# Plane copies of paired blocks on ScalarE, home tiles reloaded one by one, two down products between the seventh and fifth products

## The diff under test

- The split and join copies of the paired blocks (`pair_split`, `pair_join`) run on ScalarE; before, VectorE ran them. For the second pair each step comes one chunk later.
- The first two attention tiles of the first pair are split into parts in the fourth block's chunk 9, and the first home tile block (`home4`) is the buffer of the normalised tiles, reloaded tile by tile once a tile's low part is made. The plan of the first pair begins with `D9` and puts `+0`, `+1` ahead of `C9`.
- The low part of the operand `A22` is made by GpSimd, its high part ahead of the three sums on ScalarE.
- In the seven products, down tiles 0 and 1 of the chunk before stand after the seventh product instead of ahead of it.
- A pair's loads are issued in the other order, the next home block's at chunk 5.

```diff
-        homes = {0: (at("home4", 140, [P, T, D], F32), at("home5", 148, [P, T, D], F32)),
-                 1: (at("home6", 48, [P, T, D], F32), at("home7", 140, [P, T, D], F32))}
-        pair = [at("pair_a", 188, [P, T, D], F32), at("pair_b", 196, [P, T, D], F32)]
+        home4 = at("home4", 188, [P, T, D], F32)
+        homes = {0: (home4, at("home5", 148, [P, T, D], F32)),
+                 1: (at("home6", 48, [P, T, D], F32), at("home7", 188, [P, T, D], F32))}
+        pair = [at("pair_a", 140, [P, T, D], F32), at("pair_b", 196, [P, T, D], F32)]
+        def normed(q, i):
+            return home4 if q == 0 and i == 0 else pair[i]
...
-            ("x0 x1 H D9 A0 x2 D10 A1 x3 C9 +0 A2 +1 J1 x4 A3 +2 +3 La x5 D0 Sa A4 +4 J2 x6 A5 +5 R0 J3 x7 X0 X1 A6 +6 X2 X3 A7 +7 Lb D1 D3 "
+            ("D9 A0 x2 r2 D10 +0 A1 x3 r3 +1 J1 C9 A2 x4 H +2 A3 x5 +3 La D0 J2 Sa A4 +4 x6 A5 +5 R0 J3 x7 X0 X1 A6 +6 X2 X3 A7 +7 Lb D1 D3 "
...
# GpSimd, between
+                    if step == "Z":
+                        pool.wait_ge(x2_hi_done, operand_count(q, 4, True))
+                        low(op_lo[OP_A22][:], kept_b[:], op_hi[OP_A22][:]).then_inc(a22_lo_done, 1)
...
# ScalarE
+            def pair_split(q, i, t):
+                m = tile_count(q, i, t) - 3 * T
+                act.wait_ge(ln1_done, tile_count(q, i, t))
+                act.wait_ge(x_planes_stored, 16 * (m - 1))
+                act.copy(x_planes[:], normed(q, i)[:, t, :].bitcast(U16).rearrange("p (d h) -> p h d", h=2)).then_inc(x_split, 1)
+            def pair_join(q, i, t):
+                act.wait_ge(x_planes_turned[t % 2], 16 * ((tile_count(q, i, t) - 3 * T - 1) // 2 + 1))
+                act.copy(normed(q, i)[:, t, :].bitcast(U16).rearrange("p (k s h) -> p k h s", k=K, h=2),
+                         x_turned[t % 2][:].rearrange("p k (h s) -> p k h s", h=2)).then_inc(x_joined, 1)
+            def reload_tile(t):
+                act.wait_ge(xt_lo_done, attention_count(0, t))
+                act.dma_start(home4[:, t, :], xb_dram[4][:, t, :]).then_inc(x_tile_loaded[t], 16)
...
# ScalarE, gate_up_only
                     pair_steps(0, c)
+                    if c == C - 2:
+                        attention_high(0, 0)
+                        attention_high(0, 1)
+                    elif c == C - 1:
+                        reload_tile(0)
+                        reload_tile(1)
...
# TensorE, seven_products
                     product(s, 2, c)
                     if c:
-                        down_a_tile(s, c - 1, 0)
-                        down_a_tile(s, c - 1, 1)
                         pe.wait_ge(sum_made, sum_count(s, "up_a", c - 1))
...
                     product(s, 7, c)
+                    if c:
+                        down_a_tile(s, c - 1, 0)
+                        down_a_tile(s, c - 1, 1)
                     pe.wait_ge(p1_taken, C * s + c + 1)
...
# VectorE, gate_up_only
-                    pair_steps(0, c, ("norm", "spli", "join", "stat"))
+                    pair_steps(0, c, ("norm", "stat"))
...
+                    if c == C - 2:
+                        attention_low(0, 0)
+                        attention_low(0, 1)
```

More of the change, by code:

```diff
@@ L124, in preln_attention_ghost_ffn @@
         op_whole = [at(f"op_whole{i}", w_at[i] + 6, [P, 2, BT], F32) for i in range(7)]
-        kept_b = at("kept_b", 188, [P, 2, BT], F32)
+        kept_b = at("kept_b", 140, [P, 2, BT], F32)
         kept_a = at("kept_a", 180, [P, K, BT], F32)
@@ L279, in preln_attention_ghost_ffn @@
         b_kept = sem("b_kept")
+        a22_lo_done = sem("a22_lo_done")
         s_made = sem("s_made")
@@ L644, in preln_attention_ghost_ffn @@
         q_plan = [
-            ("x0 x1 H D9 A0 x2 D10 A1 x3 C9 +0 A2 +1 J1 x4 A3 +2 +3 La x5 D0 Sa A4 +4 J2 x6 A5 +5 R0 J3 x7 X0 X1 A6 +6 X2 X3 A7 +7 Lb D1 D3 "
+            ("D9 A0 x2 r2 D10 +0 A1 x3 r3 +1 J1 C9 A2 x4 H +2 A3 x5 +3 La D0 J2 Sa A4 +4 x6 A5 +5 R0 J3 x7 X0 X1 A6 +6 X2 X3 A7 +7 Lb D1 D3 "
              "Sb C10 D4 Z D6 R1 D7 W").split(),
-            ("A0 +0 x2 F Y A1 +1 x3 A2 +2 x4 A3 +3 La x5 D0 Sa A4 +4 x6 A5 +5 R0 x7 X0 X1 A6 +6 X2 X3 A7 +7 Lb D1 D2 Sb D3 D4 Z D5 R1 "
+            ("A0 +0 x2 F Y A1 +1 x3 A2 +2 x4 A3 +3 La x5 D0 Sa A4 +4 x6 A5 +5 R0 J3 x7 X0 X1 A6 +6 X2 X3 A7 +7 Lb D1 D2 Sb D3 D4 Z D5 R1 "
              "D6 D7 D8 D9 D10 W").split(),
@@ L652, in preln_attention_ghost_ffn @@
         Q_BANKS = [range(0, 4), range(0, 4), (5, 6, 7, 4)]
-        last_at = [188, 192, 196, 200, w_at[9], w_at[9] + 6, w_at[10], w_at[10] + 6] + early[:3]
+        last_at = [140, 144, 196, 200, w_at[9], w_at[9] + 6, w_at[10], w_at[10] + 6] + early[:3]
         h_slot_last = [(at(f"h_slot_last_hi{c}", kib, [P, BT], F32R), at(f"h_slot_last_lo{c}", kib + 2, [P, BT], F32R))
@@ L679, in turned2_count, with operand_count @@
             return K * (3 + 2 * q + i) + k + 1
-        def operand_count(q, i):
-            return K * 4 + 9 * q + i + 1
+        def operand_count(q, i, high=False):
+            return K * 4 + (9 if high else 8) * q + i + 1
         def split_tiles():
@@ L892, in load_pair @@
             def load_pair(q, i, n):
-                sp.dma_start(pair[i][:], xb_dram[n]).then_inc(x_loaded[i], 16)
+                sp.dma_start(normed(q, i)[:], xb_dram[n]).then_inc(x_loaded[i], 16)
             def load_home(q, i):
@@ L984, in _ @@
                 turn_tiles(0, c)
-            sp.wait_ge(xt_hi_done, attention_count(0, 0))
+            sp.wait_ge(attn_done, attention_count(0, 1))
             for i in range(2):
                 sp.wait_ge(hb_stored[i], 32 * len([k for k in KEPT if k % 2 == i]))
-            for c in KEPT[:4]:
+            for c in KEPT[:1]:
                 load_kept(0, c)
             turn_pair(0, [(1, T - 1)])
+            for c in KEPT[1:4]:
+                load_kept(0, c)
             sp.wait_ge(attn_done, attention_count(0, 7))
@@ L998, in _ @@
                 sp.wait_ge(s_made, 6 * (s + 1))
-                sp.wait_ge(x2_lo_done, operand_count(s, 8))
+                sp.wait_ge(x2_lo_done, operand_count(s, 7))
+                sp.wait_ge(a22_lo_done, s + 1)
                 if ahead:
+                    load_pair(s + 1, 0, 4 + 2 * (s + 1))
                     load_pair(s + 1, 1, 5 + 2 * (s + 1))
-                    load_pair(s + 1, 0, 4 + 2 * (s + 1))
-                    sp.wait_ge(out_stored[1], 16 * (s + 2))
-                    load_home(s + 1, 0)
                 for c in range(C - 1):
@@ L1007, in _ @@
                         turn_tiles(s + 1, c)
+                    if ahead and c == 5:
+                        sp.wait_ge(out_stored[1], 16 * (s + 2))
+                        load_home(s + 1, 0)
                     sp.wait_ge(hb_lo_done, C * s + c + 1)
@@ L1334, in pair_normalise @@
                 for t in range(T):
-                    act.activation(pair[i][:, t, :], pair[i][:, t, :], ACT.Identity, bias=bias[:, t:t + 1],
+                    act.activation(normed(q, i)[:, t, :], normed(q, i)[:, t, :], ACT.Identity, bias=bias[:, t:t + 1],
                                    scale=scale[:, t:t + 1]).then_inc(ln1_done, 1)
+            def pair_split(q, i, t):
[7 more added lines that the diff above has]
+                         x_turned[t % 2][:].rearrange("p k (h s) -> p k h s", h=2)).then_inc(x_joined, 1)
             def pair_steps(q, c):
@@ L1341, in pair_steps @@
                         pair_normalise(q, int(step[4]))
+                    elif step[:5] == "split":
+                        pair_split(q, int(step[5]), int(step[6]))
+                    elif step[:4] == "join":
+                        pair_join(q, int(step[4]), int(step[5]))
+            def reload_tile(t):
+                act.wait_ge(xt_lo_done, attention_count(0, t))
+                act.dma_start(home4[:, t, :], xb_dram[4][:, t, :]).then_inc(x_tile_loaded[t], 16)
             def gate_up_only(b):
@@ L1357, in gate_up_only @@
                     act.copy(h_hi[c % 2][0:n, :], h_whole[c % 2][0:n, :]).then_inc(h_hi_done, 1)
-                    if c == C - 1:
-                        for i in range(2):
-                            act.wait_ge(comb_stored[i], 32 * 4)
+                    if c == C - 2:
+                        act.wait_ge(comb_stored[0], 32 * 4)
+                        act.wait_ge(comb_stored[1], 32 * 3)
                     if c >= 2:
@@ L1378, in attention_high @@
                     act.wait_ge(product_done, p_count(q - 1, 5, C - 1))
-                act.copy(xt_pair[j % 2][0][:].rearrange("p k s -> p (k s)"), pair[i][:, t, :]).then_inc(xt_hi_done, 1)
+                act.copy(xt_pair[j % 2][0][:].rearrange("p k s -> p (k s)"), normed(q, i)[:, t, :]).then_inc(xt_hi_done, 1)
             def between(q):
@@ L1388, in between @@
                         keep_combined(int(arg))
+                    elif kind == "r":
+                        reload_tile(int(arg))
+                    elif kind == "J":
+                        pair_join(q, 1, int(arg))
+                        if q == 0 and arg == "1":
```

(28 more changed lines are left out.)

## The program it belongs to

```python
def _layernorm(x, axis=-1, eps=1e-05):
    m = jnp.mean(x, axis=axis, keepdims=True)
    v = jnp.var(x, axis=axis, keepdims=True)
    return (x - m) / jnp.sqrt(v + eps)

# attention, EMBED_DIM 512, HEAD_DIM 16
qT, kT, vT = (jnp.swapaxes(jnp.einsum('bse,ef->bsf', x, W), 1, 2) for W in (Wq, Wk, Wv))
attn_weights = jax.nn.softmax(jnp.einsum('bes,bfs->bef', qT, kT) / np.sqrt(HEAD_DIM), axis=-1)
attn = jnp.einsum('bse,ef->bsf', jnp.swapaxes(jnp.einsum('bef,bfs->bes', attn_weights, vT), 1, 2), Wo)

# feed-forward, INTER 1376
gate = jnp.einsum('bsh,oh->bso', x, lut[gate_idx])
up = jnp.einsum('bsh,oh->bso', x, lut[up_idx])
ffn = jnp.einsum('bsh,oh->bso', jax.nn.silu(gate) * up, lut[down_idx])

x = x + _L0_attn_ref(_layernorm(x), ...)
x = x + _L0_ffn_ref(_layernorm(x), ...)
```

## Where the time went without the edit

| what | value |
|---|---|
| time, median of 3 (range) | 1040.34 us (1039.06 to 1042.17) |
| the profiled execution: own time, span | 1040.25 us, 1038.1 us |
| mean granted TensorE clock | 0.988 |
| TensorE matmul busy | 971.8 us (94%) |
| VectorE busy | 697.4 us (67%) |
| ScalarE busy | 484.8 us (47%) |
| GpSimd busy | 130.9 us (13%) |

### One profiled run, no edit

How to read it: one execution, slowest core, us unless ns; L and a number is a source line. 1 busy time by engine, 2 the same in 40 slices (tenths; PEclk the granted TensorE clock), 3 DMA queues, 4 the chain that set the end, 5 groups by cost and what they waited for, 6 DMA issues and landing times.

```text
span 1038.1 us, 12621 instructions
## 1 busy us (share of the span) xinstructions
PE 971.8 (94%) x4384; PEld 792.5 (76%) x4384; DVE 697.4 (67%) x1313; ACT 484.8 (47%) x767; POOL 130.9 (13%) x126
## 2 busy tenths in 40 slices
PE   6989989999999999999999679889999999999998
PEld 5878868787888778888787458667776887777777
DVE  6889989899999733233478946775556655545541
ACT  5889998888899522212133314333222431222210
POOL 2333300000000000111133200021111000111110
PEclk9999999999999999999999889999999999999999
DMA  7989712301112272553766683776677733665551
GB/s 250 211 186 157 122 40 89 127 8 49 49 69 72 105 280 92 190 148 102 223 229 223 234 252 126 259 239 217 218 219 232 286 130 143 221 224 183 182 205 59
DMA packets 117102, 172.61 MB, mean 166 GB/s; under 512 B 52320, under 2 KB 71408, under 8 KB 112368
## 3 DMA queue, kind: packets, MB, share of 16 engines
q1 hardware_dynamic: 80240, 95.51, 28.4%
q10 hardware_dynamic: 27936, 69.87, 20.5%
q0 software_dynamic: 8864, 6.43, 4.6%
HBM read 103.29 MB, written 66.26 MB: 163 GB/s over the span
## 4 chain that ended last, share of the span: by engine, by line
PE 55%; DVE 23%; ACT 8%; issue 7%; DMA 4%; ACTq 2%; POOL 1%; SPq 0%; DVEq 0%
PE bank L1575 18%; PE bank L1566 16%; PE bank L1798 11%; PE bank L1508 7%; DVE part L1881 3%; DVE bn L1858 2%; DVE picked L1881 2%; ACTq L1370 1%; DMA ring_comb<-comb_scratch 1%; DVE ha_lo L1900 1%; ACT ha_hi L1439 1%; POOL rstd L1068 1%; ACT part L1143 1%; DVE w_whole L2169 1%; ACT comb_hi L1324 1%
## 5 line engine op out<-in xcount | busy, mean ns | idle before, releaser
L1143 ACT ACTIVATE part<-high_bit,lut,lut_step 128x512 f32<-128x512 uint8 x198 | 152.9, 809 | 10.7 <-DVE part L1881 8.6
L1566 PE MATMUL bank<-x2t_hi,w_hi 128*128 128x512 f32 (+1 forms) x352 | 137.5, 391 | 3.2 <-DVE x2t_lo L1978 3.2
L1566 PE MATMUL bank<-x2t_lo,w_hi 128*128 128x512 f32 (+1 forms) x352 | 137.1, 389 | 0.0
L1566 PE MATMUL bank<-x2t_hi,w_lo 128*128 128x512 f32 (+1 forms) x352 | 137.1, 389 | 0.0
L1798 PE MATMUL bank<-op_hi,ring_comb 128*128 128x512 f32 (+1 forms) x352 | 108.8, 390 | 3.6 <-DVE u L2331 2.3
L1881 DVE COPY_PREDICATED part<-bit_mask,part 128x512 f32<-128x512 uint8 x132 | 98.0, 742 | 1.4 <-ACT part L1143 1.4
L1798 PE MATMUL bank<-op_hi,ring_plain 128*128 128x512 f32 (+1 forms) x264 | 81.5, 390 | 0.9 <-DVE op_whole L2286 0.9
L1798 PEld LDWEIGHTS bank<-op_hi,ring_comb 128*128 128x128 f32 (+1 forms) x352 | 65.1, 185 | 19.1 <-issue 2.7
L1566 PEld LDWEIGHTS bank<-x2t_hi,w_hi 128*128 128x128 f32 (+1 forms) x352 | 65.2, 185 | 18.3 <-issue 4.0
L1566 PEld LDWEIGHTS bank<-x2t_lo,w_hi 128*128 128x128 f32 (+1 forms) x352 | 65.2, 185 | 14.9
L1566 PEld LDWEIGHTS bank<-x2t_hi,w_lo 128*128 128x128 f32 (+1 forms) x352 | 65.2, 185 | 14.4
(11 more groups left out here) (253 smaller groups left out, 2227.2 us busy)
## 6 DMA issues: line engine op xcount, KB each, us to landing
ring_comb<-comb_scratch ACTq DMA_DIRECT2D x44, 512.0 KB, 7.2
ring_plain<-plain_scratch ACTq DMA_DIRECT2D x44, 384.0 KB, 3.6
x_planes_scratch<-x_planes SPq DMA_DIRECT2D x24, 256.0 KB, 4.4
comb_scratch<-comb_hi ACTq DMA_DIRECT2D x11, 512.0 KB, 2.7
comb_scratch<-comb_lo ACTq DMA_DIRECT2D x11, 512.0 KB, 3.7
h_scratch<-hb_hi SPq DMA_DIRECT2D x22, 256.0 KB, 6.9
h_scratch<-hb_lo SPq DMA_DIRECT2D x22, 256.0 KB, 7.4
xg<-in_L_attn_x ACTq DMA_DIRECT2D x5, 1024.0 KB, 6.1
```

Source lines behind the costliest of these rows:

```text
L1143: act.activation(tile, high, ACT.Identity, bias=entry, scale=step).then_inc(leaf_made, 1)
L1566: last = pe.matmul(tile[0:n, :], a, x, start=(k == 0 and j == 0), stop=(k == K - 1 and j == 2))
```

## A guess before measuring

TensorE was taken to bound the kernel except at two places where it waits, the passage and the down products: 1040.3 - 20 - 11 = 1009 us, 8 times in 10 between 1001 and 1023 us.

## On the chip

The edit saved 2.4% of the run time.

The change made the kernel faster: 1016.48 us, median of 4 runs (1013.36 to 1018.67), against 1041.05 us of the kernel before beside it, a ratio of 0.9764 with a 95% interval of 0.9733 to 0.9794. That is 24.6 us, a little short of the 31 us predicted; the time lies inside the range.

What follows compares the result with a forecast made beforehand.

Steps and rivals of the forecast that it cites:

- The down products: Seven products: the seventh, 1.4 us, now covers nearly all of the 12.5 us in 18 waits for ha's low part; 11 us gained.
- The passage: Fourth block to first pair: copies off VectorE and +0, +1 ahead of C9 gain 20 of 25.5 us.
- 16.9 us of waits: In the passage, TensorE waits 6.0 us for h's low part, 3.6 for the first attention tile, 7.3 at the third.
- TensorE's own 5.4 us: In the passage, a ScalarE chunk with copies of about 1.05 us takes about as long as TensorE's, leaving some waits.
- The clock's share: Over 56 us at the passage the granted clock is 0.82 and 0.87 of full: at most 8.6 us more to gain.
- The relief of VectorE: In the passage, each chunk adds a split of 1.78 us and a join of 0.75 us to VectorE's queue, now removed.
- 7.3 us at the third attention tile: In the passage, TensorE waits for the bank freed by +0, queued behind C9; putting +0 ahead helps gain the 20 us.
- GpSimd's low part of A22: In the seven products, slower on GpSimd but needed only by the sixth product in order, so it costs nothing.
- The way to a slower time: ScalarE held at joins by transposes delays silu and weight loads: 34 us lost, about 1043 us; chance of slower 0.05.

## Review

### Why the prediction was right, and where it missed

**The main cause.** The time fell from 1041.05 to 1016.48 us, and half of that comes from the place of two down products in each chunk of the seven products. Put back ahead of the seventh product, alone, they cost 12.0 us (1028.5 against 1016.5 us): TensorE again waits some 0.6 us or more in nearly every chunk, 15.7 us in all, for the low part of ha, the hidden units of the pair's first half. One product in between covers that wait. Most of what the profiles show of the other half lies in the passage between the fourth block and the first pair, from the end of chunk 9's products to the first of the seven, which fell from 80.1 to 70.9 us in the profiles: 5.4 us of it by the copies' move to ScalarE, as the kernel with all split and join copies back on VectorE shows (76.2 us there, 1020.4 us in all), 3.9 us by the rest of that passage's edits together.

**The down products: right.** The forecast was that the seventh product, 1.4 us long, would cover nearly all of the waits for ha, and give 11 us; 12.0 were measured, and the waits fell from 12.5 us to 2.3. A wait costs more than itself: in the profiles the second span of seven products fell by 7.2 us while its waits for ha fell by 4.6. A part of the rest is that the six matmuls behind a wait take 1.65 us in place of 1.52.

**The passage: the step that failed.** The forecast took 20 us there, out of 16.9 us of waits and 8.6 us for a clock below full, by the sentence that a chunk on ScalarE would take about TensorE's own 5.4 us; 9.3 us were measured, and the move of the copies is 5.4 of them. TensorE's idle time in the passage fell by 6.8 us, from 18.4 to 11.6, and the time of its matmuls by 2.5, from 61.8 to 59.3, with the granted clock at 0.89 before and 0.95 after. The total came out inside its range because the down products gave what was forecast and the range reached to 1023 us, not because the passage was right.

ScalarE became what VectorE had been, the engine that lags. One chunk of its timeline in the changed kernel, from one silu to the next, with the norm ahead of it:

```profile
569.01 2.93 ACT L1348 ACTIVATE pair_b<-pair_b,shift_kept,rstd_kept 128x512 f32<-128x512 f32 x4
571.85 0.57 ACT L1385 ACTIVATE h_silu<-bank 128x512 f32<-128x512 f32 x1
572.32 1.03 ACT L1337 CAST comb_hi<-comb_whole 128x1024 fp32r<-128x1024 f32 x1
573.25 0.62 ACT L1389 CAST h_hi<-h_whole 128x512 fp32r<-128x512 f32 x1
574.64 0.33 ACTq L1342 DMA_DIRECT2D comb_scratch<-comb_hi  x1
575.00 0.45 ACTq L1342 DMA_DIRECT2D comb_scratch<-comb_lo  x1
575.55 1.04 ACT L1355 COPY x_planes<-pair_b 128x1024 uint16<-128x1024 uint16 x1 [1.68 <-DVE comb_lo L1944]
576.50 1.35 ACT L1359 COPY home<-x_turned 128x1024 uint16<-128x1024 uint16 x1
577.72 0.58 ACT L1385 ACTIVATE h_silu<-bank 128x512 f32<-128x512 f32 x1
```

From silu to silu that is 5.9 us; the chunk after it, with two attention tiles, took 7.3, and the one before it, with a norm, 11.0. The join costs 1.35 us, where 1.05 was assumed, and ScalarE's arithmetic stands for 1.68 us, in which it waits for VectorE's comb_lo and then issues the stores of comb_hi and comb_lo (0.33 and 0.45 us). The silu at 571.85 us comes straight behind the 2.93 us of the norm, and VectorE stands until it is done:

```profile
572.52 0.69 DVE L2251 TENSOR_TENSOR h_whole<-bank,h_silu 128x512 f32<-128x512 f32 x1 [2.67 <-ACT h_silu L1385]
```

From this h the low part is made for which TensorE waits, and that wait fell only from 6.0 us to 3.7.

The clock's share was too large as well, since a part of it was counted twice: the granted clock was already down while TensorE waited, at 0.74 in the 6.0 us wait for h and at 0.80 in the 7.3 us wait at the third attention tile. By these four figures that is an estimated 3.0 of the 8.6 us.

The relief of VectorE was sized wrong too. The split's 1.78 us before were 0.69 us of work (its time wherever GpSimd was idle) and a wait of about 1.1 us until GpSimd's subtraction beside it had ended. Without the split, the same wait falls on the instruction that follows. VectorE's line and then GpSimd's, in the changed kernel:

```profile
574.53 2.28 DVE L2213 TENSOR_TENSOR w_whole<-w_hi,w_lo 128x1024 f32<-128x1024 f32 x1
...
573.95 1.78 POOL L1073 TENSOR_TENSOR h_lo<-h_whole,h_hi 128x512 fp32r<-128x512 f32 x1 [6.90 <-ACT h_hi L1389]
```

This sum of weights took 1.2 us before and takes 2.28 here. For each chunk VectorE was spared about 1.4 us (0.69 and 0.75), not the 2.53 reckoned with. The Trainium skill, SBUF — State Buffer, section Who interferes with whom, says that a VectorE instruction with two inputs in SBUF contends with a GpSimd instruction that reads SBUF, and that the order of issue decides which of the two blocks. The trace agrees: GpSimd's subtraction starts first, and the sum ends 1.08 us after it.

Some of the waits came back later in the passage. The forecast counted 7.3 us at the third attention tile as gained by putting +0, the add that frees the tile's bank, ahead of C9, the combining of chunk 9's weights. C9 now stands ahead of the fifth attention tile, where TensorE waited 2.6 us, and the normalised tiles came 2.1 us late. With C9 put back ahead of +0, alone, the third tile waited only 1.9 us, both later waits were gone, and the passage was not longer but shorter, 68.2 us. So with the other edits in place that order gained nothing in the profiles.

**GpSimd's low part of A22: right in the sum, wrong in the reason.** The low part of this operand, which the change gives to GpSimd, was said to cost nothing because it is needed late. But GpSimd's subtraction holds up VectorE, whose own takes 3.31 us beside it instead of 1.22, and TensorE then waits 3.0 us for the first product's operand, where it waited 0.9 before. It also spares a later wait of 2.3 us, so that giving it back to VectorE left the time as it was (1017.1 against 1016.5 us).

**The way to a slower time, in part come true.** The forecast named ScalarE standing at a join until a transpose has landed, at 3.4 us in each of ten chunks. In the profiled execution it occurred once, and longer, since that transpose took 14.7 us to land:

```profile
735.08 1.03 ACT L1355 COPY x_planes<-pair_b 128x1024 uint16<-128x1024 uint16 x1
745.72 1.33 ACT L1359 COPY pair_a<-x_turned 128x1024 uint16<-128x1024 uint16 x1 [9.62 <-DMA x_turned<-x_planes_scratch]
746.92 0.62 ACT L1502 ACTIVATE gate_b<-gate_b 128x512 f32<-128x512 f32 x1
```

Silu stood behind the join for 9.6 us. TensorE waited 4.4 us in the same stretch, until 747.7 us, and its matmuls from there to 752.6 us ran at a granted clock of 0.50, the 1.2 GHz level. The first span of seven products gave only 2.7 us in all, its granted clock falling from 1.00 to 0.97. But what TensorE waited for was a load of the ring of weights that ScalarE had issued at about 731 us, ahead of the join, and that landed up to 16.0 us later: the transpose and the weights were late together, and the join did not make the weights late. Who joins does not decide it either, as far as single profiles show: with the second pair's copies on VectorE the span took 158.0 us all the same, with a wait of 4.0 us for another load. It took 151.2 us with C9 put back ahead of +0, 152.6 with all copies on VectorE, and 154.9 with the second pair's home load ahead of chunk 0.

**Open.** Why transfers come late in the first span of some executions is not settled. With a 1 MB load moved out of that stretch no transpose took over 5.9 us in the profile, but two kernels that kept the load there stayed at 6.5 and 6.7 us, and the median was 1015.2 us. Nor were the early attention tiles, the tile reloads and the new order of the stored hidden units' loads tried one by one, so the 3.9 us are not divided among them.

### What to carry to other kernels

Where an in-order engine waits a little in every round for a result that is nearly done, put an independent piece of work as long as the wait in between: moving two lines gave half of the gain here. Before moving work to an idler engine, write out that engine's whole round, with its own waits, and compare that with the round it must keep; its mean busy share, 47% for ScalarE here, does not show it. Where a wait and a low clock fall in the same stretch, count the clock only over the time in which the engine works. An instruction that takes longer in one stage than in another may be partly a wait, as VectorE's split was here (up to 1.78 us beside GpSimd, 0.69 alone), and the wait stays when the instruction goes.

### What the runs showed of the hardware that was not expected

- A ScalarE copy of 1024 words of 16 bits that gathers the planes takes 1.04 us; the one that scatters them back into words takes 1.35. On VectorE the two take 0.69 and 0.75.
- VectorE's 128x1024 subtraction takes 1.22 us alone and 3.31 us when it starts beside GpSimd's subtraction of the same size, which takes 3.19.
- A transposing load landed 3.4 to 4.3 us after its issue by the medians of the eight traces, and in the slowest case after 14.7 us, in a stretch where the 16 DMA engines were busy throughout while little was moved (share, then GB/s, last in the line, of the changed kernel's window):

```profile
734.00:740.00 6.00, 6.00 (x29) 4.95 (x28) 2.48 (x4) 1.57 (x2) 0.00 (x0) 1.00 1.07 136
```
